# Output stage: four places in the output buffer instead of two, and loops of four tiles

### What is the reference?

```python
sw = softmax((xm @ W_slice.T + b_slice) / temp, axis=-1)      # slice weights, 8192 x (8 heads * 64)
ot = _hydra(st, ...)                                          # 64 x 512, small
...
out = jnp.einsum('bhgc,bhng->bhnc', ot, sw).transpose(0, 2, 1, 3).reshape(B, N, D_INNER)
return out @ out_w.T + out_b
...
x = x + _L0_ffn_ref(...)[0]
```

### What does the change do?

The output buffer gets four places with a semaphore each. VectorE's and ScalarE's loops take four tiles in one turn, and the waits for stores count 16 per turn of four tiles. The two PSUM banks, TensorE's loop and the loads stay as they are.

```diff
-            ob = sb("ob", [P, 2, C], c=c6)
+            ob = sb("ob", [P, 4, C], c=c6)
...
-            y_stored = [sem(f"y_stored{u}") for u in range(2)]
+            y_stored = [sem(f"y_stored{u}") for u in range(4)]
...
                 @block.vector
                 def _(dve):
-                    def pair(i):
-                        for u in range(2):
-                            tile = i * 2 + u
+                    def four(i):
+                        for u in range(4):
+                            tile = i * 4 + u
                             wait(dve, y_stored[u], i * 16)
                             dve.wait_ge(y_done, tile + 1)
                             dve.wait_ge(biased, tile + 1)
-                            nc.vector.tensor_tensor(ob[:, u, :], flat(x_sb[:, ds(tile, 1), :]), p_y[u][:],
+                            nc.vector.tensor_tensor(ob[:, u, :], flat(x_sb[:, ds(tile, 1), :]), p_y[u % 2][:],
                                                     ALU.add).then_inc(y_added, 1)
-                    loop(dve, NT // 2, pair)
+                    loop(dve, NT // 4, four)
...
-                    for u in range(2):
-                        pool.wait_ge(y_stored[u], 16 * (NT // 2))
+                    for u in range(4):
+                        pool.wait_ge(y_stored[u], 16 * (NT // 4))
...
                 @block.scalar
                 def _(act):
-                    def pair(i):
-                        for u in range(2):
-                            tile = i * 2 + u
+                    def four(i):
+                        for u in range(4):
+                            tile = i * 4 + u
                             rows = tile * P
                             rows = rows if isinstance(rows, int) else act.snap(rows)
                             act.wait_ge(y_added, tile + 1)
                             act.dma_start(t["out"][ds(rows, P), :], ob[:, u, :]).then_inc(y_stored[u], 16)
-                    loop(act, NT // 2, pair)
-                    for u in range(2):
-                        act.wait_ge(y_stored[u], 16 * (NT // 2))
+                    loop(act, NT // 4, four)
+                    for u in range(4):
+                        act.wait_ge(y_stored[u], 16 * (NT // 4))
```

### What did one profiled run look like?

How to read it: one execution, slowest core, us unless ns; L and a number is a source line. 1 busy time by engine, 2 the same in 40 slices (tenths; PEclk the granted TensorE clock), 3 DMA queues, 4 the chain that set the end, 5 groups by cost and what they waited for, 6 DMA issues and landing times. The chain is left out here.

```text
span 1869.2 us, 24260 instructions
## 1 busy us (share of the span) xinstructions
PE 1627.7 (87%) x5844; PEld 1006.1 (54%) x5844; DVE 1467.1 (78%) x4230; ACT 1300.7 (70%) x1893; POOL 1122.0 (60%) x983
## 2 busy tenths in 40 slices
PE   7997799999999999999999999964888978873898
PEld 6784355555555555555555555542444534443777
DVE  5664799999999999999999999986799855416122
ACT  2336988889888889888898888903988876821000
POOL 2333777777787878877777777845246555200710
PEclk9998999999999999999999999976999998965999
DMA  7576999999899999899999989724343230410576
GB/s 188 186 254 247 351 341 336 341 355 351 333 344 342 351 354 344 336 346 343 356 343 342 335 342 356 272 64 139 110 178 100 78 98 35 147 52 0 143 202 189
DMA packets 150089, 463.78 MB, mean 248 GB/s; under 512 B 33530, under 2 KB 103439, under 8 KB 141526
## 3 DMA queue, kind: packets, MB, share of 16 engines
q1 hardware_dynamic: 105730, 369.34, 52.3%
q0 software_dynamic: 33792, 83.86, 15.0%
q10 hardware_dynamic: 10448, 9.26, 1.4%
HBM read 428.84 MB, written 51.65 MB: 257 GB/s over the span
## 5 line engine op out<-in xcount | busy, mean ns | idle before, releaser
L763 POOL DMA_INDIRECT near<-node_table,column x576 | 728.7, 1265 | 217.7 <-issue 158.4
L734 ACT ACTIVATE seen<-adj 128x5120 bf16<-128x5120 f32 (+1 forms) x128 | 462.0, 3609 | 2.0
L729 ACT ACTIVATE seen<-adj 128x8192 bf16<-128x8192 f32 x64 | 450.0, 7031 | 15.9 <-PEq L344 9.8
L656 PE MATMUL p_f<-adj,fold_diag 128*128 128x512 f32 x768 | 391.6, 619 | 9.8 <-PEq L344 9.6
L656 PE MATMUL p_f<-half,fold_diag 128*128 128x512 f32 x640 | 299.8, 600 | 0.0
L676 PE MATMUL p_o<-near,ident 128*128 128x256 f32 x1280 | 295.3, 387 | 3.1 <-DVE near L578 3.1
L676 PEld LDWEIGHTS p_o<-near,ident 128*128 128x128 f32 x1280 | 249.5, 195 | 64.9 <-issue 32.4
L1350 ACT ACTIVATE ex<-logit,top 128x64 f32<-128x64 f32 x528 | 175.7, 338 | 18.6 <-DVE top L1287 18.5
L578 DVE TENSOR_TENSOR near<-near,w 128x1280 f32<-128x1280 f32 x128 | 185.2, 1488 | 2.2
L656 PEld LDWEIGHTS p_f<-half,fold_diag 128*128 128x128 f32 x640 | 117.3, 191 | 123.6 <-issue 123.6
L811 DVE SCALAR_TENSOR_TENSOR half<-adj 128x2560 f32<-128x2560 f32 x64 | 181.0, 2828 | 0.0
(11 more groups left out here) (323 smaller groups left out, 2604.9 us busy)
## 6 DMA issues: line engine op xcount, KB each, us to landing
adj<-in_adj SPq DMA_DIRECT2D x64, 4096.0 KB
slice_weights_t<-sw_t SPq DMA_DIRECT2D x66, 256.0 KB, 2.0
big<-slice_weights_t SPq DMA_DIRECT2D x66, 256.0 KB, 3.0
near<-node_table,column POOLq DMA_INDIRECT x576
node_table<-row_out SPq DMA_DIRECT2D x64, 132.0 KB, 3.7
resid<-residual_rows SPq DMA_DIRECT2D x64, 132.0 KB, 3.3
near<-node_table SPq DMA_DIRECT2D x64, 132.0 KB, 14.2
x_rows<-resid SPq DMA_DIRECT2D x64, 128.0 KB, 2.6
```

The costliest lines, as they stand in the source:

```text
L656: mm = pe.matmul(p_f[u][:, side * SPAN:(side + 1) * SPAN], fold_diag[:, g * P:(g + 1) * P], src[:, block * SPAN:(block + 1) * SPAN], start ...
L729: nc.scalar.activation(seen[:], adj[:, u, :], ACT.Sign, accum_out=count[:, tile:tile + 1]).then_inc(counted, 1)
L734: nc.scalar.activation(seen[:, at], adj[:, tile % 2, at], ACT.Abs, accum_out=totals[:, part, tile:tile + 1]).then_inc(counted, 1)
L763: pool.indirect_dma_start(out=near[:, tile % NEARS * SLOTS + k, :], out_offset=None, in_=node_table, in_offset=bass.IndirectOffsetOnAxis(a ...
```

### What were the times without the change?

| what | before |
|---|---|
| median of 3 runs | 1871.57 us (1870.55 to 1872.79) |
| the profiled execution | 1871.02 us, span 1869.2 us |
| TensorE busy over the span | 1627.7 us (87%) |
| VectorE busy | 1467.1 us (78%) |
| ScalarE busy | 1300.7 us (70%) |
| GpSimd busy | 1122.0 us (60%) |
| output stage, first matmul to end of span | 1738.8 us to 1869.2 us |
| granted TensorE clock in that stage | 1.00 of full speed |
| DMA engines' busy share, 1785 to 1812 us | 0.73, 211 GB/s |

### Faster or slower?

The kernel now needs 0.75% less time.

The changed kernel took 1857.78 us (median of 4 runs, 1856.80 to 1858.88), the kernel before 1872.18 us (1870.55 to 1873.65, 4 runs). The ratio is 0.9925, 95% interval 0.9905 to 0.9944. Forecast were 1863.2 us and 1861.0 to 1867.5 us: the direction was right, the gain of 14.4 us is larger than the range allowed, whose fast end was a gain of 10.6 us.

What follows compares the result with a forecast made beforehand. TensorE was to bound the output stage: 66 tiles of 1.78 us, 117.5 us, against 119.6 + 8.3 - 1.8 = 126.1 us before, a gain of 8.6 us. Predicted time 1863.2 us, range 1861.0 to 1867.5 us.

Steps and rivals of the forecast that it cites:

- what bounds the stage: Output stage: TensorE would set the pace once the waits went, 66 tiles of 1.78 us, 117.5 us against 126.1 us before.
- VectorE's wait for stores: Output stage: VectorE's 48.0 us idle until a store of `ob` was done should vanish with four places.
- TensorE's wait for adds: Output stage: TensorE's 6.3 us idle ended by VectorE's add should vanish too; this was the least gain expected.
- the load margin: Output stage: weight loads of 3.0 us each have three tiles, 5.3 us, ahead of use, so denser traffic should not reach TensorE.
- the tail: After TensorE's last work: the last add and the scatter of the extra rows were forecast to stay.
- TensorE's free pace: Output stage: 1.78 us a tile, from 80 matmuls, ten tiles, in 17.79 us taken as running without a wait.
- a gain of 10 us: Output stage: the gain the forecast allowed if the stretch of 80 matmuls was still a little slow.
- 8.6 us: Output stage: the forecast gain, from 126.1 us busy and idle after the first matmul to 117.5 us.

### Why the gain came, and why the forecast was too small

**The main cause.** The output stage ran at the pace of its stores, and now runs at TensorE's. With two places, a place is used again after two tiles, which TensorE does in 2 x 1.73 = 3.46 us. An add, its store's landing and the steps between took some 3.9 to 4.2 us (two starts of an add on either side of a wait for a store were 4.17 us apart, another two 3.89 us). VectorE was idle 48.0 us until stores were done, and 22.5 us more that the profile gives to TensorE ended 0.29 or 0.41 us behind a store's landing as well. TensorE, which needs the add of two tiles before, lost 11.9 us. With four places VectorE waited for no store and the time went from 1872.18 to 1857.78 us. Two more kernels show that it is the round of a place against the number of places that counts: with three places the time was 1858.23 us, and with two places and stores of half a tile, which leave out half of the output and land in 2.3 us instead of 2.9 us, it was 1858.02 us. With two places and whole stores but the loops still over four tiles, it was 1869.93 us, and four PSUM banks on top of that made it 1868.04 us, against 1872.49 us for the kernel before beside them. The Trainium skill names the pattern (Perfetto Trace Analysis, section Optimization Strategy): the same gap repeating on the engine that should be saturated can mean that there are too few buffers for the next tile. Here it showed, in the stretches worked in pairs, as waits of 0.2 to 0.7 us of TensorE before every second tile.

**Right: what bounds the stage, and what it turns into.** The forecast said that VectorE's wait for stores and TensorE's wait for adds would vanish, and that TensorE would then bound the stage. Both waits went, from 48.0 and 6.3 us to none, and the chain that ended last became one piece of 512 matmuls.

**Right: the load margin and the tail.** The loads were forecast to stay ahead of their use, though traffic gets denser. They landed in 3.7 us instead of 3.0 us (median; the longest took 4.2 us), inside the 5.2 us of three tiles, and no matmul waited. From the start of the last matmul to the end of the span it was 4.6 us before and 4.8 us after.

**Wrong in size: TensorE's free pace.** The forecast took 1.78 us a tile from a stretch of 80 matmuls in 17.79 us, called it a run without a wait, and made the stage 66 x 1.78 = 117.5 us. The free pace is 1.73 us, and the stage took 114.2 us. The forecast allowed that the stretch might be a little slow, but put that at a gain of 10 us; the stage gained 11.9 us. The stretch was not free: it begins with a start after a wait, and holds two short waits of the weight loads, which the chain that ended last did not set apart. The groups of the kernel before around it, 1824 to 1843 us (busy, mean ns, idle before and what ended it):

```profile
L2041 PE MATMUL p_y<-z_out,big 128*128 128x256 f32 x84 | 18.8, 383 | 0.7 <-DVE ob L2055 0.7
L2041 PEld LDWEIGHTS p_y<-z_out,big 128*128 128x128 f32 x83 | 15.6, 190 | 3.5 <-DVE ob L2055 1.3 <-issue 0.3
L2055 DVE TENSOR_TENSOR ob<-x,p_y 128x256 f32<-128x256 f32 x11 | 4.5, 420 | 16.2 <-DMA out<-ob 8.8 <-PE p_y L2041 7.3
```

and from its timeline, 0.23 and 0.28 us idle before weight loads:

```profile
1828.82 11.95 PEld L2041 LDWEIGHTS p_y<-z_out,big 128*128 128x128 f32 x56 [0.23 <-DVE ob L2055]
...
1841.05 6.99 PEld L2041 LDWEIGHTS p_y<-z_out,big 128*128 128x128 f32 x33 [0.28 <-issue]
```

VectorE still waited 8.8 us for stores here, and a mean of 383 ns a matmul, against 379 ns without waits, gives the stretch away. The start times of the single matmuls give the rest. Without waits they lie 0.216 us apart, so that 80 matmuls, the last at its full 0.38 us, take 79 x 0.216 + 0.38 = 17.44 us. In this stretch some lie further apart: by 0.10 us behind the first, by 0.10 us at the wait at 1828.82 and by 0.15 us at the wait at 1841.05. The sum is 17.79 us, as the chain had it. Ten tiles in the changed kernel's stream take 10 x 8 x 0.216 = 17.3 us; the forecast counted 0.5 us more, 0.35 us of it for the start and the two waits and 0.16 us because the last matmul of a piece has none behind it that overlaps it. The whole stage of the kernel before showed 13.6 us of idle time of the weight loads that ended with VectorE's add, where the matmuls showed 6.3 us:

```profile
PEld p_y L2041 <- DVE ob L2055: 13.6, 20, 1.1
...
PE p_y L2041 <- DVE ob L2055: 6.3, 14, 0.7
```

(waits in the output stage of the kernel before: us in total, times, longest us.) The other part of the loss sat in TensorE's busy time, 119.6 us against 114.2 us. By the start times, 16 starts after an idle gap hid 0.27 us each there, 4.3 us together (in the pairs of tiles it shows as 3.72 us busy for 16 matmuls, against 2 x 1.73 = 3.46 us without a wait). Seven shorter waits of the weight loads, with no gap between matmuls, hid 1.1 us more. So the loss is 6.5 us of idle time (8.3 to 1.8) and 5.4 us of busy time, 11.9 us together, where the forecast reckoned 8.6 us. By the Trainium skill (Perfetto Trace Analysis, section Tensor Engine Instruction (MATMUL, LD_WEIGHTS)) the profiler estimates a matmul's end from its size and does not observe it. The rows agree in so far as the same 528 matmuls have two busy sums; no run shows an end by itself.

**Not in the forecast: the spread of the kernel before.** The forecast stood 8.4 us under its 1871.57 us (its own sum of 8.6 us would have given 1863.0 and not 1863.2 us), and the measured gain was 14.4 us. Of the 6.0 us between, the pace of TensorE accounts for 3.3 us, that slip for 0.2 us, and time outside the matmuls of the stage for 0.2 us. The remaining 2.3 us lie in the executions: the profiled one of before took 1871.02 us, 1.2 us under its median of 1872.18, the profiled one of after 1858.88 us, 1.1 us over its median. With the right pace alone the forecast would have been 1871.6 - 11.9 = 1859.7 us. The kernel before had 1864.81 to 1876.75 us in 21 runs; the three kernels in which stores held up next to nothing had 1855.41 to 1859.41 us in 14 runs. So the spread went with the waits for stores, but no run shows what made one execution of the kernel before slower than another.

### What carries over to other kernels?

A ring of n output places is deep enough when n tiles of the slowest engine last longer than one place's add, store and semaphore steps, with the landing times that hold under the denser traffic of the faster kernel: here 2 x 1.73 us was less than 3.9 us, and 3 x 1.73 us was enough even at landings of 3.3 us. The free pace of a pipelined engine is not to be read from a stretch that merely shows no idle piece: check that its users wait for nothing else there, compare the mean duration of one instruction, and read the weight loads' waits as well as the matmuls'. An engine to which the profile gives the end of a wait is not always what ended it: compare the landing of the store that the instruction also needed. In these kernels a wide spread between runs went with two places that were too few, and a profile of one execution can then miss part of the difference between the medians.

### What was not expected of the hardware?

Halving a store, 64 rows instead of 128, cut its landing only from 2.9 to 2.3 us, on the queue of ScalarE, with loads of 256 KB under way; by these two values a straight line would leave 1.7 us for a store of nothing. The Trainium skill (DMA: Bandwidth & Descriptors, section Anatomy of one DMA — SWDGE (gpsimd) path) gives, for the GpSimd path, about 2.0 us fixed and the bytes at 436 GB/s on top. By that, as an estimate, a store of 64 KB less would save 0.15 us; the traces have 0.6 us, and they decide. That there was less traffic beside it may be a part, as the loads also landed in 2.6 us instead of 3.0 us; no run here separates the two. And these 0.6 us of the store, which is no work of the main engine, moved the kernel by as much as two more places did.
